# Softmax weights spread in one bf16 pass as three parts on three rows of each head, with another table of filler products

## What was changed

`pi` gets each head on three rows, 4 rows apart, since the logits are now formed with the head's column three times (`TERMS * HCOLS` columns of `invm` in place of 4). Two VectorE operations per tile subtract the upper bf16 halves: the first on the rows of the second and third part, the other on those of the third. `spread` then reads the upper halves of the fp32 words of `pi` and of the 0/1 matrix as bf16 tensors, so that each of its six products is one bf16 pass whose sum over the three rows is the weight. The 0/1 matrix and the marks of the parts are laid out by eight more small DMA transfers (two for each of four groups of partitions). The table FILL names how many fillers stand at each place of the steps 0 to 2.

```diff
+TERMS = 3
+FILL = {(0, 0): 9, (0, 2): 3, (0, 3): 4, (0, 4): 6, (0, 5): 6, (1, 1): 12, (1, 3): 5, (1, 4): 5, (1, 5): 5, (2, 0): 3, (2, 2): 2, (2, 5): 2}
...
+            for g in range(0, P, 32):
+                rows = slice(g, g + TERMS * HCOLS)
+                heads = rows_ident[g:g + HCOLS, 0:C, :]
+                sp.dma_start(hrows_sb[rows], heads.unsqueeze(0).to_broadcast([TERMS, HCOLS, C, P])
+                             ).then_inc(terms_in, 16)
...
+            def fill_slot(s, place):
+                fill(ps_o[:, :] if s < 2 else ps_t[:, :], FILL.get((s, place), 0))
...
             def spread(t, cs):
-                    pe.wait_ge(pi_ready, t + 1)
+                    pe.wait_ge(pi_ready, 2 * (t + 1))
...
-                                            hrows_sb[:, c, :], pi[:, :, :].rearrange("h b n -> h (b n)"),
+                                            hrows_bf[:, c, :], pi_tops,
...
                 if 0 in rr:
                     total(rr[0])
-                if s == 0:
-                    fill(ps_o[:, :], 10)
+                fill_slot(s, 0)
                 if s >= 1:
                     project(s + 1, range(1 if s == 1 else 2, 5))
-                if s == 1:
-                    fill(ps_o[:, :], 10)
+                fill_slot(s, 1)
...
                 at = C - 1 if s == 1 else 1
+                fill_slot(s, 2)
                 spread(s, range(0, at))
-                if s < 2:
-                    fill(ps_o[:, :], 4)
+                fill_slot(s, 3)
...
                     spread(s, range(at + 1, C))
+                fill_slot(s, 4)
...
                     total(rr[3])
+                fill_slot(s, 5)
                 if s >= 2:
                     combine(s - 2, range(5, C))
                 logits(s + 1)
...
+            def split_pi(t, i):
+                if i == 0:
+                    dve.wait_ge(pi_summed, t + 1)
+                else:
+                    dve.wait_ge(pi_ready, 2 * t + 1)
+                nc.vector.scalar_tensor_tensor(pi_flat, pi_tops, less_top[:, i:i + 1], pi_flat, ALU.mult, ALU.add)\
+                    .then_inc(pi_ready, 1)
...
                 if s >= 3:
                     take_out(s - 3)
+                split_pi(s, 0)
                 if s >= 3:
                     stats_mid(s - 3)
+                split_pi(s, 1)
+                if s >= 3:
                     aggr_mid(s - 3)
...
             sum_guard(s)
             compare_counts()
+            split_pi(s, 0)
             stats_mid(s - 3)
             choose_low()
+            split_pi(s, 1)
...
             sum_guard(s + 1)
-            split_y(1)
+            first_y(1)
+            split_pi(s + 1, 0)
+            second_y(1)
+            split_pi(s + 1, 1)
```

More of the change, by code:

```diff
@@ L103, in vit_block @@
         hcols_sb = sb("hcols_sb", [P, C, 32])
-        tcols = sb("tcols", [P, C, 32])
+        tcols = sb("tcols", [P, C, TERMS * HCOLS])
+        of_term = sb("of_term", [P, TERMS])
+        less_top = sb("less_top", [P, TERMS - 1])
         ri_sb = sb("ri_sb", [P, C + 1, P])
         hrows_sb = ri_sb[:, 0:C, :]
+        hrows_bf = hrows_sb.bitcast(BF16).rearrange("p c (n e) -> p c n e", e=2)[:, :, :, 1]
         ident = ri_sb[:, C, :]
@@ L135, in vit_block @@
         pi = sb("pi", [P, 2, SEQ + 1])
+        pi_flat = pi[:, :, :].rearrange("h b n -> h (b n)")
+        pi_tops = pi_flat.bitcast(BF16).rearrange("h (n e) -> h n e", e=2)[:, :, 1]
         sp = sb("sp", [P, 2])
@@ L253, in vit_block @@
         tcols_ready = sem("tcols_ready")
+        terms_in = sem("terms_in")
+        terms_set = sem("terms_set")
+        less_top_ready = sem("less_top_ready")
         nmx_ready = sem("nmx_ready")
@@ L257, in vit_block @@
         exp_done = sem("exp_done")
+        pi_summed = sem("pi_summed")
         pi_ready = sem("pi_ready")
@@ L386, in _ @@
             sp.dma_start(ln2gb_sb[:], ln2_gb).then_inc(ffn_in, 16)
+            sp.wait_ge(consts_in, 16)
+            sp.wait_ge(terms_set, 1)
+            for g in range(0, P, 32):
[3 more added lines that the diff above has]
+                             ).then_inc(terms_in, 16)
+                marks = rows_ident[0:TERMS, C, 0:TERMS]
+                sp.dma_start(of_term[rows], marks.unsqueeze(1).to_broadcast([TERMS, HCOLS, TERMS])
+                             ).then_inc(terms_in, 16)
             sp.wait_ge(b1_step, 2)
@@ L1131, in _ @@
             nc.vector.memset(to_second[:, PATCHES:P], 1.0).then_inc(ones_set, 1)
+            nc.vector.memset(of_term[:], 0.0).then_inc(terms_set, 1)
             nc.vector.memset(yT[HALF:HALF + 3, :, 1, :], 1.0).then_inc(memsets, 1)
@@ L1253, in temp_cols_in @@
                 dve.wait_ge(attn_in, 16 * N_ATTN)
-                nc.vector.tensor_tensor(tcols[:], hcols_sb[:], temp_rows_sb[:], ALU.mult).then_inc(tcols_ready, 1)
+                heads = slice(0, HCOLS)
+                nc.vector.tensor_tensor(tcols[:, :, :].rearrange("p c (i h) -> p c i h", i=TERMS),
+                                        hcols_sb[:, :, heads].unsqueeze(2).to_broadcast([P, C, TERMS, HCOLS]),
+                                        temp_rows_sb[:, :, heads].unsqueeze(2).to_broadcast([P, C, TERMS, HCOLS]),
+                                        ALU.mult).then_inc(tcols_ready, 1)
             def norms(t):
@@ L1280, in place_norms @@
                     dve.wait_ge(logits_done, t)
-                nc.vector.tensor_tensor(invm[:, :, 0:HCOLS].rearrange("p (c b) h -> p c b h", b=IPT),
-                                        tcols[:, :, 0:HCOLS].unsqueeze(2).to_broadcast([P, C, IPT, HCOLS]),
+                nc.vector.tensor_tensor(invm[:, :, 0:TERMS * HCOLS].rearrange("p (c b) h -> p c b h", b=IPT),
+                                        tcols[:, :, :].unsqueeze(2).to_broadcast([P, C, IPT, TERMS * HCOLS]),
                                         inv[:, 1, :].rearrange("p (c b) -> p c b", b=IPT).unsqueeze(3)
-                                        .to_broadcast([P, C, IPT, HCOLS]), ALU.mult).then_inc(invm_ready, 1)
+                                        .to_broadcast([P, C, IPT, TERMS * HCOLS]), ALU.mult).then_inc(invm_ready, 1)
             def row_max(t):
@@ L1298, in sum_guard, with terms @@
                 dve.wait_ge(pi_scaled, 2 * (t + 1))
-                nc.vector.tensor_scalar(pi[:, :, SEQ], sp[:], 1e-8, None, ALU.add).then_inc(pi_ready, 1)
+                nc.vector.tensor_scalar(pi[:, :, SEQ], sp[:], 1e-8, None, ALU.add).then_inc(pi_summed, 1)
+            def terms():
+                dve.wait_ge(terms_in, 16 * 2 * (P // 32))
+                nc.vector.tensor_scalar(less_top[:, 0:1], of_term[:, 0:1], 1.0, None, ALU.subtract)\
+                    .then_inc(less_top_ready, 1)
+                nc.vector.tensor_scalar(less_top[:, 1:2], of_term[:, 2:3], -1.0, None, ALU.mult)\
+                    .then_inc(less_top_ready, 1)
+            def split_pi(t, i):
+                if t == 0 and i == 0:
+                    dve.wait_ge(less_top_ready, 2)
+                if i == 0:
[4 more added lines that the diff above has]
+                    .then_inc(pi_ready, 1)
             def spread_view():
@@ L1466, in split_y, with first_y @@
             def split_y(t):
+                first_y(t)
+                second_y(t)
+            def first_y(t):
                 n = width(t)
@@ L1473, in split_y, with second_y @@
                     .then_inc(y_step, 1)
+            def second_y(t):
+                n = width(t)
+                rest = y_rest[:, t % 2, :, 0:n]
                 dve.wait_ge(y_step, 2 * t - 1)
@@ L1544, in _ @@
                     norms(0)
+            terms()
             dve.wait_ge(abs_done, 1)
```

## The program it belongs to

```python
w = (x @ w_qkv).reshape(b, n, h, -1).transpose(0, 2, 1, 3)
w_normed = w / jnp.maximum(jnp.sqrt(jnp.sum(w * w, axis=2, keepdims=True)), 1e-12)
logits = jnp.sum(w_normed * w_normed, axis=-1) * temp
Pi = jax.nn.softmax(logits, axis=-1)
Pi_norm = Pi / (jnp.sum(Pi, axis=-1, keepdims=True) + 1e-08)
dots = jnp.einsum('bhn,bhnd->bhd', Pi_norm, w * w)[:, :, None, :]
out = -(w * Pi[..., None]) * (1.0 / (1.0 + dots))
...
# feed-forward: the weights are ternary, by a quantile of |W|
thresh = jnp.quantile(absW, sparsity)
q = jnp.sign(W) * (absW > thresh)
```

## The kernel as it stood

| what | value |
|---|---|
| time, median of two runs | 180.54 us |
| the profiled execution, its time / its span | 179.09 / 177.3 us |
| TensorE busy, weight loads busy | 155.4 us (88%), 138.5 us (78%) |
| VectorE / ScalarE / GpSimd busy | 128.6 us (73%) / 96.3 us (54%) / 60.5 us (34%) |
| VectorE busy from 90 to 110 us, from 110 to 130 us | 18.25 of 20, 18.95 of 20 us |
| chain that ended last | TensorE 40%, VectorE 19%, issue 17%, ScalarE 8%, GpSimd 8%, DMA 5% |
| a VectorE pass over 128x192 f32 (L1463) | 0.31 us |

### Its profile

One profiled execution on the slowest core, in us unless ns is written; L12 is line 12 of the kernel. 1 busy time (PEld: TensorE's weight loads), 2 busy tenths in 40 slices (PEclk: granted clock), 3 DMA queues, 4 the chain that ended last, 5 costly groups with the idle time before them and its releaser, 6 DMA issues.

```text
span 177.3 us, 4390 instructions
## 1 busy us (share of the span) xinstructions
PE 155.4 (88%) x1651; PEld 138.5 (78%) x1654; DVE 128.6 (73%) x407; ACT 96.3 (54%) x232; POOL 60.5 (34%) x115
## 2 busy tenths in 40 slices
PE   0589999978798979999999997799899999999990
PEld 0546899967477669988888896789899979899890
DVE  6044757767478995698989889899999747566641
ACT  0218695566685385759777747385812513555030
POOL 2003346675100022042322336150856244233511
PEclk9999999999999995799999999569999999999998
DMA  6999993011000000000000000000000000010101
GB/s 211 275 323 311 368 290 88 4 2 4 0 0 0 4 2 4 0 2 4 0 4 0 6 2 0 4 0 0 4 0 0 4 22 24 0 40 9 48 3 44
DMA packets 6904, 9.32 MB, mean 53 GB/s; under 512 B 3267, under 2 KB 4579, under 8 KB 6884
## 3 DMA queue, kind: packets, MB, share of 16 engines
q1 hardware_dynamic: 6146, 7.22, 14.1%
q10 hardware_dynamic: 738, 1.84, 3.3%
HBM read 8.25 MB, written 0.80 MB: 51 GB/s over the span
## 4 chain that ended last, share of the span: by engine, by line
PE 40%; DVE 19%; issue 17%; ACT 8%; POOL 8%; DMA 5%; ACTq 1%; POOLq 0%; DVEq 0%
PE ps_o L544 9%; DMA flat<-in_w_t 5%; PE ps_b L529 4%; ACT signs L792 4%; PE ps_w L496 4%; DVE wp L1310 2%; PE ps_l L467 2%; PE ps_c L437 2%; DVE wwp L1312 2%; POOL h L1076 2%; PE ps_w L628 2%; PE ps_b L467 2%; PE ps_o L455 2%; ACT pi L850 2%; DVE wide L1377 2%
## 5 line engine op out<-in xcount | busy, mean ns | idle before, releaser
L496 PE MATMUL ps_w<-hT_all,wqkv_sb 96*128 96x128 f32 (+1 forms) x192 | 29.3, 297 | 0.0
L496 PEld LDWEIGHTS ps_w<-hT_all,wqkv_sb 96*128 96x128 f32 x192 | 25.3, 202 | 0.8
L544 PE MATMUL ps_o<-wout_sb,oT 128*128 128x192 f32 x96 | 21.5, 366 | 0.0
L437 PEld LDWEIGHTS ps_c<-twos_bf,cmask 128*128 128x128 bf16 x359 | 13.2, 97 | 6.6 <-DVE cmask L1177 5.6
L792 ACT ACTIVATE signs<-lo,cand 128x896 bf16<-128x896 uint16 x16 | 16.6, 1039 | 2.9 <-DVE cand L1185 2.3
L1015 POOL TENSOR_TENSOR att<-ds,inv_sum 128x12 f32<-128x12 f32 x8 | 3.0, 372 | 44.1 <-DVE ds L1323 44.1
L544 PEld LDWEIGHTS ps_o<-wout_sb,oT 128*128 128x128 f32 x96 | 17.5, 213 | 0.0
L792 ACT ACTIVATE signs<-hi,cand 128x896 bf16<-128x896 uint16 x15 | 15.6, 1041 | 3.3 <-DVE cand L1185 3.1
L437 PE MATMUL ps_c<-twos_bf,cmask 128*128 128x2 bf16 x359 | 13.7, 164 | 2.7 <-DVE cmask L1177 2.5
L529 PE MATMUL ps_b<-pi,ri_sb 128*128 128x132 f32 x96 | 15.9, 306 | 0.0
L1185 DVE SCALAR_TENSOR_TENSOR cand<-ps_c,qs,base 128x1 f32<-128x1 f32 x31 | 6.7, 215 | 11.4 <-PE ps_c L447 11.2
(11 more groups left out here) (214 smaller groups left out, 420.0 us busy)
## 6 DMA issues: line engine op xcount, KB each, us to landing
x_sb<-in_x_t SPq DMA_DIRECT2D x8, 384.0 KB, 12.4
out<-fin SPq DMA_DIRECT2D x16, 48.0 KB, 1.9
flat<-in_w_flat SPq DMA_DIRECT2D x2, 288.0 KB, 7.2
tokw_sb<-in_tok_w ACTq DMA_DIRECT2D x1, 576.0 KB, 5.2
flat<-in_w_t ACTq DMA_DIRECT2D x2, 288.0 KB, 7.9
wqkv_sb<-in_w_qkv SPq DMA_DIRECT2D x2, 288.0 KB, 12.5
wout_sb<-in_w_out SPq DMA_DIRECT2D x1, 576.0 KB, 17.9
w1t_sb<-in_w_t SPq DMA_DIRECT2D x2, 288.0 KB, 16.2
```

Of the source, the lines that this page charges most:

```text
L437: last = nc.tensor.matmul(cnt_part, cmask[:, k * P:(k + 1) * P], twos_bf[:, int(both), :], start=(k == 0), stop=(k == chunks - 1))
L496: last = nc.tensor.matmul(ps_w[:, c // 3, (c % 3) * n:(c % 3 + 1) * n], wqkv_sb[:, k, c * P:(c + 1) * P], hT_all[:, k, at:at + n], start=( ...
L544: last = nc.tensor.matmul(ps_o[:, 0:D], oT[:, t % 2, c, :], wout_sb[:, c, :], start=(c == 0), stop=(c == C - 1))
```

## A guess before measuring

The prediction took TensorE and the chain of rounds to bound much of the kernel's middle, with VectorE nearly full in the steady steps. Its terms, -2.4 - 0.3 - 0.9 + 0.7 + 2.0 + 0.4, gave -0.5: 180.5 to 180.0 us, range 176.5 to 183.0.

## Timing with the edit

The kernel now needs 1.6% more time.

The kernel with the change takes 183.74 us, the median of 11 runs (181.63 to 184.91); the kernel before takes 180.99 us beside it. The ratio is 1.0155, with a 95% interval from 1.009 to 1.0219: slower by about 1.5%, and outside the range that was forecast. The profiled execution of the change is one of its longer ones (184.47 us, span 182.7), so stages are compared here, and not spans alone.

What follows compares the result with a forecast made beforehand.

Steps and rivals of the forecast that it cites:

- six bf16 passes: One tile's spread on TensorE: a quarter to a third of the fp32 time, giving back about 1.1 us per tile.
- the steady steps: Three steps where VectorE is nearly full: little of TensorE's saving is on the path, 0.1 us less each.
- the step shrinks by 2.4 us: Half-clock stretch from 66.9 to 72.8 us: if the new fillers hold TensorE's clock, about 2.4 us less.
- fillers cost 2.0 us on the path: New fillers ahead of logits and counts delay them: 2.0 us added, of 2.4 of fillers on the path.
- 0.4 in the third step: The new fillers of the third step add about 0.4 us.
- The costs listed for the first two steps: Fillers ahead of two logits push back 1.3 and 1.1 us, partly hidden; six ahead of first step's last count, 0.4.
- the last stage, forecast at 0.2 us less: Behind 105 us: 0.9 less from the spread of tile 6, against 0.7 more from the splits.
- fillers and clock, forecast to cancel: Held clock gives 2.4 us less; fillers add 2.0 on the path and 0.4 in the third step.
- the spread of tile 6: Behind 105 us, at half clock: from 2.85 us to about 0.8, but starting a microsecond later, so 0.9 less.
- the splits push the threshold and the second ternary matrix back by 0.7: Behind 105 us: both splits come first on VectorE and delay these two by some 0.7 us.
- The rival: The clock falls all the same and fillers are pure delay: 184.5 us; slower by over 2% got 0.09.

## Review

### Why the prediction was wrong

The change makes the kernel slower by 1.55%, 183.74 us against 180.99. The main cause is the pair of split passes, the two subtractions of upper bf16 halves from `pi`, that it puts on VectorE for each tile. With these passes left out, and the same products and fillers, the kernel took 180.01 us where the kernel before took 180.47 beside it, a ratio of 1.0048: by the ratios about two thirds of the loss is gone, by the medians all of it. The largest single piece lies in step 1. There the two passes of tile 1 stand in VectorE's order behind 4.1 us of work on the low keys of the quantile, and TensorE sat idle for 2.52 us in front of the spread; the next candidate came 2.04 us late. Moving only these two passes ahead of the low keys gave 181.37 us, ratio 1.0076, and brought that candidate 1.24 us forward; the other 0.80 are about the length of the two passes (0.75 us). A smaller part of the loss is the new fillers of step 0, which cost 1.77 us there, beside a gain of 1.38 us later from the clock that they hold.

Point by point:

- Forecast: six bf16 passes take a quarter to a third of the fp32 ones. Right within rounding: 0.52 us against 1.51 at full clock, just over a third, and 0.84 against 2.85 at half.
- Forecast: in the steady steps little of it is on the path; 0.1 us less each. Right in size: the 11 rounds of this stretch take 26.59 us in place of 26.88, or 0.29 less. Each split pass took 0.35 us there rather than the estimated 0.25, and `invm`, three times as wide, 0.30 rather than 0.20. VectorE was idle for 0.31 us ahead of the last candidate before the change, so that it had some room for them.
- Forecast: if the fillers hold the clock, the step shrinks by 2.4 us. The clock did hold: it is 1.00 from 68 to 76 us where it was 0.50 to 0.81 in the kernel before (half clock lasted there from 66.7 to 73.5 us, a little longer than the forecast read), and twelve passes of the projection take 1.50 us in place of 2.91. But the stage gained 1.38 us net. With the five fillers ahead of its logits left out too it took 9.63 us in place of 11.64, a gain of 2.0. With the old fillers the clock fell there, and in step 1 as well, and the kernel took 186.55 us in four runs. So the old table would have been no better.
- Forecast: fillers cost 2.0 us on the path, and 0.4 in the third step. The costs listed for the first two steps are 1.3, 1.1 and 0.4, which is 2.8 and not the 2.4 of which the sum takes 2.0. Step 0 alone lost 1.77 us, about as forecast, and the five of step 1 cost 0.62; in the kernel before with the new fillers alone the 11 rounds from the middle of step 2 on took 0.35 us more. With twelve fillers of step 0 and five of step 1 left out, step 0 was back at 13.11 us, 0.23 above before. But they can't be called pure delay: without them the clock fell around the start of step 1, sixteen passes took 3.76 us instead of 2.03, and with the splits moved as well the kernel still had a ratio of 1.008.
- The step that failed is one that the forecast left out: the order on VectorE in step 1. It priced the split passes by their length (0.25 us each, a little in the steady steps) and looked at where they stand only behind 105 us. In step 1 the sum that ends `pi` stands ahead of the low keys; the change left the two passes behind them. A term of +2.0 us was missing, and with it a forecast of 180.0 becomes one of 182.0. The rest up to the measured time is the last stage, forecast at 0.2 us less and measured at 0.7 to 1.2 more, and fillers and clock, forecast to cancel and measured at 0.4 more.
- Forecast: the spread of tile 6 falls by 2 us and starts a microsecond later: 0.9 less; the splits push the threshold and the second ternary matrix back by 0.7. The first half failed too. From the last candidate to the logits of tile 7 the kernel before took 17.28 us (101.44 to 118.72), the change 17.75. The logits need `invm`, an operation of VectorE, as well as the products ahead of them on TensorE. In the kernel before both ended at 118.62 us. The chain of waits had named TensorE, but VectorE was level with it: with the new fillers in the kernel before TensorE was done 0.40 us early, and the stretch still took 17.28 us. So TensorE's gain was worth nothing here; after the change it stood idle for 0.90 us in front of the logits, and the stretch went with VectorE. Without splits it took 17.48 us, so the splits account for 0.27 of the 0.47 us. The last stage as a whole lost 1.17 us in the profiled execution, 0.70 to 0.76 in four other kernels with the splits, and nothing with the fillers alone. So the 0.7 forecast for the splits fits, and the 0.9 to set against it did not come.
- The rival, a clock that falls all the same and 184.5 us, named a time near the measured one, but in the main loop the clock did not fall. In the profiled execution, though, the half clock behind the quantile lasted from 113.5 to 127 us, where it had ended at 118 in the kernel before. That is about 0.4 us of the last stage: with the splits of tile 1 moved it ended by 120, and the stage was that much shorter.

What stays open: how the loss of the last stage divides between the splits and the clock in an average execution. In the kernel without splits the clock fell a second time there, and the stage took 76.96 us against 75.86, which hides what their absence gave back. Open too is whether the new transfers at the start cost a few tenths of a microsecond.

### What to carry to other kernels

When a change hands work from one engine to another, the price isn't the work's length but its place in the second engine's queue: ask for each such operation what stands ahead of it there, and what else stands in line behind the operation that waits for it. Here two passes of 0.35 us each, behind 4.1 us of other work, made a candidate 2.04 us late. Where two engines end at the same time, shortening one gives nothing, whatever the chain of waits names. Fillers that hold TensorE's clock are to be judged stage by stage, since they cost where they stand (1.77 us here) and pay in a stage behind (1.38 us).

### What the runs showed of the hardware

In two kernels TensorE's clock fell to half behind a stretch in which the engine had waited for no more than 0.72 us at a time. With the old fillers and the bf16 spread it was at 0.50 from about 55 us on, with 17 fillers fewer than the change from about 56 us. In front of it, in the last round of step 0, the engine had waited 0.72 and 0.67 us for the mask of a count, where before the longer fp32 spread had stood. In the kernel before, with that spread, the clock was 1.00 in the same place. So making products cheaper cost the products behind them their clock in these traces.

At half clock TensorE stayed there while it was busy without a break: the windows from 68 to 72 us of the kernel before, and from 120 to 124 us of the kernel without splits, show 4.00 of 4.00 us busy at 0.50.
